# Four graph layers on one core: the joints between the layers, and where the coefficients are made

**Trace summary.** The page is one execution under the profiler, slowest core; times in us unless marked ns, Lnnn a source line. Parts: engine busy times, 40 slices in busy tenths (PEclk is TensorE's granted clock), DMA queues, the critical chain, the costliest instruction groups (busy, mean ns, idle before and its releaser), DMA issues. The chain is left out here.

```text
span 2633.1 us, 57751 instructions
## 1 busy us (share of the span) xinstructions
PE 2121.7 (81%) x13342; PEld 1711.0 (65%) x13342; DVE 2019.7 (77%) x4935; ACT 1730.9 (66%) x4659; POOL 1516.2 (58%) x1992
## 2 busy tenths in 40 slices
PE   3799999999859999836767663699999999999354
PEld 2798999999749999835666663355555555555343
DVE  5597999999827777748999994488887888887432
ACT  1354666665549999837666661688888888886332
POOL 4488766766766666237777764765555555520222
PEclk9899999999969999968888896799999999999655
DMA  3465666666549999836887775455555545543898
GB/s 83 94 182 153 192 187 189 187 180 178 162 136 284 295 288 291 263 104 193 249 246 236 240 234 182 132 156 148 155 158 151 148 145 158 158 134 105 333 409 324
DMA packets 494086, 516.53 MB, mean 196 GB/s; under 512 B 55864, under 2 KB 410688, under 8 KB 493952
## 3 DMA queue, kind: packets, MB, share of 16 engines
q1 hardware_dynamic: 448480, 398.16, 48.2%
q0 software_dynamic: 45472, 116.88, 15.3%
HBM read 335.68 MB, written 179.14 MB: 196 GB/s over the span
## 5 line engine op out<-in xcount | busy, mean ns | idle before, releaser
L904 POOL DMA_INDIRECT wide<-x_w,src_at x392 | 378.2, 965 | 172.1 <-issue 83.9
L833 PE MATMUL psum<-wide,sel 128*128 128x128 f32 x2352 | 428.9, 292 | 23.0 <-POOL sel L803 10.1
L833 PEld LDWEIGHTS psum<-wide,sel 128*128 128x128 f32 x2352 | 358.4, 208 | 29.1 <-issue 15.4
L832 PE MATMUL psum<-w_all,nhT 128*128 128x128 f32 x1568 | 314.0, 283 | 52.8 <-DMA wide<-rows_later 18.9
L832 PEld LDWEIGHTS psum<-w_all,nhT 128*128 128x128 f32 x1568 | 243.1, 196 | 64.0 <-issue 38.9
L1478 POOL DMA_INDIRECT wide<-x_w,src_at x196 | 204.7, 1045 | 84.9 <-issue 45.9
L803 POOL TENSOR_SCALAR sel<-ids,rel_now 128x128 f32<-128x128 f32 x392 | 233.2, 607 | 20.3 <-POOL rel_now L797 10.3
L1244 DVE TENSOR_TENSOR wide<-psum,wide 128x512 f32<-128x512 f32 x294 | 201.0, 684 | 47.7 <-PE psum L833 47.4
L1478 POOL DMA_INDIRECT wide<-x_w,dst_at x196 | 199.8, 1019 | 64.5 <-issue 63.5
L904 POOL DMA_INDIRECT wide<-in_x,src_at x180 | 174.9, 972 | 79.9 <-issue 41.9
L874 DVE BATCH_NORM_STATS2 o_st<-wide 128x6 f32<-128x256 f32 x588 | 205.7, 413 | 0.5 <-DVE wide L1244 0.3
(11 more groups left out here) (183 smaller groups left out, 5685.3 us busy)
## 6 DMA issues: line engine op xcount, KB each, us to landing
wide<-x_w SPq DMA_DIRECT2D x192, 520.0 KB, 20.5
wide<-rows_later SPq DMA_DIRECT2D x1176, 64.0 KB
x_w<-wide SPq DMA_DIRECT2D x98, 520.0 KB
rows_later<-wide SPq DMA_DIRECT2D x147, 256.0 KB
x_w<-wide POOLq DMA_DIRECT2D x49, 520.0 KB
wide<-rows_first SPq DMA_DIRECT2D x392, 64.5 KB
wide<-in_x SPq DMA_DIRECT2D x49, 512.0 KB
out_x<-wide POOLq DMA_DIRECT2D x49, 512.0 KB, 7.4
```

The source lines that it names most:

```text
L832: pe.matmul(o, nhT[:, c, j * P:(j + 1) * P], node_w, start=True, stop=False)
L833: mm = pe.matmul(o, sel[:, c, j, :], win[:, i.phase, c * J + j, 0:D], start=node_w is None, stop=True)
L904: pool.indirect_dma_start(gx_[:, e.phase, k, :], None, x_in, bass.IndirectOffsetOnAxis(src_at[:, a, k:k + 1], 0)).then_inc(ga[a], 16)
```

**Starting point.**

- time, median of 3 runs (lowest to highest): 2636.75 us (2632.92 to 2638.53)
- profiled execution, its own time: 2634.66 us
- its span: 2633.1 us
- TensorE busy (share of the span): 2121.7 us (81%)
- VectorE: 2019.7 us (77%)
- ScalarE: 1730.9 us (66%)
- GpSimd: 1516.2 us (58%)
- HBM traffic: 515 MB, 196 GB/s over the span

**Task.**

```python
h = relu(layernorm(x)); x = x + L0(h, edge_index, edge_type_8)    # 8 relations, mean per relation, root, bias
h = relu(layernorm(x)); x = x + L1(h, edge_index, edge_type_16)   # 2 bases, 16 relations mix them, self_weight
h = relu(layernorm(x)); x = x + L2(h, edge_index, edge_attr_9)    # spherical products, 9 coefficients per edge
h = relu(layernorm(x)); x = x + L3(h, edge_index)                 # attention, GRU cell, batch norm
```

**Modification.** The 16 rounds move from GpSimd to VectorE: five ahead of the plan's work, eleven in the first layer's first edge steps, and their result moves to a place of its own. The weights and mixing coefficients of the third layer (kind 2) are loaded and made in the second layer's (kind 1) first edge steps, the weights in columns of `w_all` behind those of the second layer; the block between the layers goes. In every layer the first row loads, node relus, transposes and, in part, statistics and selections move from behind the first edge steps into them, and the first index copies of the gathers ahead of all gathers. VectorE's wait for the weights at the start of a layer goes.

```diff
+PICK_AT = 23904
+W2_AT = R1 * D
+EARLY_ROUNDS = 5
...
+        def pick_rounds(dve, first, last):
+            acc = coef_1.rearrange("p (t b) -> p t b", b=R1)
+            for r in range(first, last):
+                dve.wait_ge(pick_s, 4 * r + 1)
+                for b in range(R1):
+                    dve.tensor_scalar(chosen[:, :, b], kind16, float(r), types[:, r * R1 + b:r * R1 + b + 1],
+                                      ALU.is_equal, ALU.mult).then_inc(pick_s, 1)
+                dve.wait_ge(pick_s, 4 * r + 3)
+                for b in range(R1):
+                    dve.tensor_tensor(acc[:, :, b], acc[:, :, b], chosen[:, :, b], ALU.add).then_inc(pick_s, 1)
...  # plan block
             def _(sp):
+                sp.dma_start(kind16, type16).then_inc(types_ld, 16)
+                sp.dma_start(types, base_w.broadcast_to([P, N_TYPE16 * R1])).then_inc(types_ld, 16)
                 sp.wait_ge(blank, 2)
...
             def _(dve):
+                dve.memset(coef_1, 0.0).then_inc(pick_s, 1)
+                dve.wait_ge(types_ld, 32)
+                pick_rounds(dve, 0, EARLY_ROUNDS)
                 dve.wait_ge(run_ld, 96)
...  # fused: GpSimd
-                        pool.tensor_copy(src_at[:, a, :], src_of[:, bass.ds(e.value * J, J)]).then_inc(s["index"], 1)
+                        if e.at_least(BUFS):
+                            copy_index(e)
...
+                    for e in range(gathered, BUFS):
+                        copy_index(number(e))
                     for e in range(gathered, GATHERED):
                         gather(number(e))
...
-                        if kind == 0 and isinstance(i.value, int) and i.value < FIRST_STEPS:
-                            pick_type(i.value)
-                        if kind == 0 and isinstance(i.value, int) and FIRST_STEPS <= i.value < LAST:
-                            pick_type(i.value - (LAST - N_TYPE16))
...  # fused: DMA issue
                     for i in range(NODES_AHEAD):
                         load_nodes(number(i))
+                    if kind == 1:
+                        load_next_weights()      # sph, sph_cols, attr, then w0 to w4 in 11 loads
                     for e in range(LEAD):
                         load_kinds(number(e + 2))
                         store_messages(sp, s["msg"], ms, number(e), row_w)
-                    for i in range(AHEAD):
-                        load_rows(sp, s["ndone"], ms, wl, number(i), row_w)
+                        if 2 <= e < 2 + AHEAD:
+                            load_rows(sp, s["ndone"], ms, wl, number(e - 2), row_w)
...  # fused: ScalarE, in the first edge steps
+                        if kind == 0 and 1 <= e.value <= 2:
+                            root_half(act, "n", NT, e.plus(-1))
                         edge_messages(e)
                         edge_evacuate(e.plus(1))
+                        if dense and e.value == 1:
+                            node_relu(number(0))
+                        if dense and e.value == 2:
+                            node_evacuate(number(0), 0)
+                            node_evacuate(number(0), 1)
...  # fused: VectorE
-                    if n_w:
-                        dve.wait_ge(s["w"], 16 * n_w)
...
                         if kind == 0:
                             edge_scales(e.plus(flipped - LEAD + 1))
+                            if e.value < 2:
+                                node_scales(e)
+                            pick_rounds(dve, *((EARLY_ROUNDS + q * (N_TYPE16 - EARLY_ROUNDS) // LEAD)
+                                               for q in (e.value, e.value + 1)))
                         if kind != 0:
                             edge_messages(e)
-                    if kind == 0:
-                        for i in range(2):
-                            node_scales(number(i))
+                        if kind == 1 and e.value == 0:
+                            next_weights()
+                        if kind == 1 and 1 <= e.value <= 3:
+                            next_mix(e.value - 1)
...  # fused: TensorE
                     for e in range(LEAD):
                         edge_products(number(e))
                         edge_transpose(number(e + flipped - LEAD))
-                    if dense:
-                        node_transpose(number(0), 0)
-                        node_transpose(number(0), 1)
+                        if dense and e == 2:
+                            node_transpose(number(0), 0)
+                            node_transpose(number(0), 1)
...  # gated_layer, the DMA issue; index copies, relus, selections and a transpose move in the same way
                     for e in range(LEAD_G):
+                        if 2 <= e < 2 + AHEAD_G:
+                            load_rows(sp, s["agg"], ms, wl, number(e - 2), D)
                         store_messages(sp, s["msg"], ms, number(e), D)
-                    for i in range(AHEAD_G):
-                        load_rows(sp, s["agg"], ms, wl, number(i), D)
...  # between fused("s1", ...) and fused("s2", ...)
-            ld, step, acc = sems("s2_ld", "s2_step", "s2_acc")
-            with nc.Block() as block:
...
-            end_phase()
```

More of the change, by code:

```diff
@@ L126 @@
 AHEAD = 2
+assert LEAD >= AHEAD + 2
 NODES_AHEAD = 3
@@ L162 @@
 GX_AT = 17664
+PICK_AT = 23904
+W2_AT = R1 * D
+assert W2_AT + C_END <= R0 * P
+EARLY_ROUNDS = 5
 class Step:
@@ L473, in build @@
         share_dram = nc.dram_tensor("share", [1, EDGES], F32, kind="Internal").ap()
+        kind16 = wide[:, PICK_AT:PICK_AT + TILES].bitcast(I32)
+        types = wide[:, PICK_AT + TILES:PICK_AT + TILES + N_TYPE16 * R1]
+        first_pick = PICK_AT + TILES + N_TYPE16 * R1
+        chosen = wide[:, first_pick:first_pick + TILES * R1].rearrange("p (t b) -> p t b", b=R1)
+        coef_1 = gx_flat[:, 0:TILES * R1]
+        pick_s = ctx.enter_context(nc.semaphore("pick"))
+        def pick_rounds(dve, first, last):
[8 more added lines that the diff above has]
+                    dve.tensor_tensor(acc[:, :, b], acc[:, :, b], chosen[:, :, b], ALU.add).then_inc(pick_s, 1)
         src_at = sb("src_at", P, BUFS, J, dt=I32)
@@ L477, in build @@
         early = [ctx.enter_context(nc.semaphore(f"early{a}")) for a in range(BUFS)]
-        index_0, shared, turned = sems("plan_index", "plan_shared", "plan_turned")
+        index_0, shared, turned, types_ld = sems("plan_index", "plan_shared", "plan_turned", "plan_types")
         ld, const, step, picked, pe_done = sems("plan_ld", "plan_const", "plan_step", "plan_pick", "plan_pe")
@@ L690, in sorted_program @@
             masked_more = part(R0 * GROUP).rearrange("p (r q) -> p r q", r=R0)
-            kind16, types, picked = part(TILES).bitcast(I32), part(N_TYPE16 * R1), part(TILES * R1)
-            picked = picked.rearrange("p (t b) -> p t b", b=R1)
             assert at[0] <= GX_AT
@@ L846, in fused @@
                          "rel0", "rel1",
-                         "ndone", "res", "xb", "mul", "zero", "types", "pick"]
+                         "ndone", "res", "xb", "mul", "zero", "next_ld", "next_zero", "next_w", "next_mix"]
                 s = dict(zip(names, sems(*[f"{name}_{n}" for n in names])))
@@ L865, in fused @@
                 src_of = src_i if kind == 0 else src_r
+                spread = prod[:, 1, 128:128 + 5 * 32].rearrange("p (k w) -> p k w", k=5)
+                sph_s = prod[:, 1, 0:R2 * 4].rearrange("p (m c) -> p m c", m=R2)
+                cols_s = prod[:, 1, 64:71]
+                w_2 = w_all[:, W2_AT:W2_AT + C_END]
+                at3 = coef[:].rearrange("p (t m) -> p t m", m=R2)
+                mix3 = mix[:].rearrange("p (t c) -> p t c", c=9)
+                pairs = spherical_pairs()
                 row_tile = lambda tab, i: tab[bass.ds(i.value * (NT * P), NT * P), :].rearrange(
@@ L895, in pool_program, with copy_index @@
                 def pool_program(pool):
+                    def copy_index(e):
+                        pool.tensor_copy(src_at[:, e.phase, :], src_of[:, bass.ds(e.value * J, J)]
+                                         ).then_inc(s["index"], 1)
                     def gather(e):
@@ L906, in gather @@
                                                     ).then_inc(ga[a], 16)
[L908 to L920, removed]
                     copied = (s["rel0"], s["rel1"])
@@ L934, in store @@
                         pool.dma_start(row_tile(x_out, i), res[:, i.phase]).then_inc(st[i.phase], 16)
-                    if kind == 0:
-                        pool.memset(coef[:, 0:TILES * R1], 0.0).then_inc(s["pick"], 1)
+                    for e in range(gathered, BUFS):
+                        copy_index(number(e))
                     for e in range(gathered, GATHERED):
@@ L990, in sp_program, with load_next_weights @@
                         load_kinds(number(e))
+                    def load_next_weights():
+                        sp.dma_start(prod[:, 1, 0:R2 * 4], sph.rearrange("p m c -> p (m c)")).then_inc(s["next_ld"], 16)
```

(107 more changed lines are left out.)

**After the run.** The edit saved 2.8% of the run time.

The changed kernel takes 2562.61 us (median; 2557.75 to 2566.37) against 2635.61 us: 73.0 us less. The ratio is 0.9722, with a 95% interval of 0.9698 to 0.9746.

The account below looks back on a forecast made before the run. The prediction held that every engine runs dry at each joint between layers while start-up pieces follow one another. Its terms, 15.5 + 12 - 1.5 + 2.5 + 8 + 8 + 7 + 3 = 54.5 us, less 5, gave 2587 us, range 2568 to 2608.

Parts of the forecast that it names:

- the 5 us: Steps behind the joints: loads and gathers still limit them, so 5 us of the 54.5 us sum would be lost again.
- the weights' wait: Start of a layer: VectorE no longer waits for the weights, counted as 2.5 us saved.
- the four joints: Between edge and node steps: earlier row loads and index copies save 8, 8, 3 and 7 us in layers one to four.
- The step that failed: First layer's joint: row loads, issued only from 105.1 us and taking 9.3 us, now start two edge steps in; 8 us saved.
- The mixing rounds: First layer: moving the rounds off GpSimd ends TensorE waits of 7.4 and 8.9 us; 12 of these 16.3 us counted.
- the plan that five of them delay: VectorE: five rounds sit ahead of the plan and may delay it by 1.5 us; the others fit into its waits.
- The block between the second and third layers: Ahead of the third layer: all engines wait there, so removing it saves about 15.5 us; its moved work is charged nothing.
- The feared other side: Second layer: coefficient and weight loads ahead of message stores hold up every edge step, plan grows; near 2645 us; slower: 0.03.
- The other joints: Second, third and fourth layers: earlier row loads, index copies ahead of gathers, and messages VectorE makes anyway; 8, 3 and 7 us.

**Why the prediction was wrong.**

The kernel became 73.0 us faster (2635.6 to 2562.6 us), where 49 us were forecast, from a sum of 54.5 us with 5 taken off. The direction was right; the time fell out of the range (2568 to 2608) because two terms of the first layer were sized too small and the 5 us were not lost.

- **The main cause of the outcome is the joints between the edge steps and the node steps.** With row loads, node work, index copies and the weights' wait put back in all layers, and the rest of the change kept, only 28.1 us of the 73.0 remained: 44.9 us were lost. The forecast counted 26 us for the four joints (8, 8, 3 and 7) and 2.5 us for the weights' wait. With the rounds' 16.7 and the block's 16.6 us, measured in the same way, that makes 78.2 us, more than the whole: the parts are not independent, as the rounds on VectorE lengthen a joint that is left as it was.
- **The step that failed: "At the first joint the rows were issued only from 105.1 us and took 9.3 us; I count 8 us."** TensorE's distance from the fifth edge product of the first layer to the sixth fell from 25.5 to 9.5 us, by 16.0. The load was one of two chains that ran side by side: rows, then selection; and statistics, root, relu, bias add, then selection. Behind both stood the first node sums, and behind these the next edge product. The forecast priced one link and gave the others no term. In the kernel before, row loads and relus were done within 0.2 us of each other. The 9.3 us are the queue's time for sixteen loads; the eight that the first nodes need were there 6.0 us after the first was issued. With the row loads alone put back behind the edge steps the distance was 23.5 us, with the node work alone 28.6 us, with both 28.5 us (25.5 us in the kernel before, whose mixing rounds run on GpSimd). With the rounds on VectorE, moving the rows alone gains nothing, the node work alone 5.0 us, both 19.0 us. Part of the gain is TensorE's clock: behind its waits the first node sums ran at a granted clock of 0.50 and took 3.55 us, now 1.78 us at 1.00.
- **The mixing rounds: 12 us counted, less 1.5 us for the plan that five of them delay, 10.5 us; 16.5 us measured.** With the rounds alone put back on GpSimd the first layer ended 16.5 us later and the kernel kept 56.3 of the 73.0 us. The mechanism was right, the size was not: the 12 us were a discount on 16.3 us of TensorE's waits, and a row of 3.6 us for GpSimd's selections in the same stretch was left out. All such waits fell from 20.1 to 4.1 us, by 16.0. GpSimd's period, 14.7 us a step with a round against steady steps of 12.68 us, shows that GpSimd held these steps up, but it prices them too high: 2.0 us for each of 16 rounds would be 32 us. The rounds on VectorE alone, with the joints as before, gave 13.9 us: there they stood ahead of the first nodes' statistics, and the distance at the first joint grew to 28.6 us.
- **The block between the second and third layers: 15.5 us counted, right in size.** Put back, it took 15.2 us in the trace (12.9 net of the next item), and the kernel lost 16.6 us in the medians. Its loads and VectorE instructions in the second layer's edge steps were charged with nothing and cost that layer's first node step 2.3 us. The feared other side, message stores held up at every step, did not come: the second layer's node steps took 339.2 us in the trace, before 346.0.
- **The start: 2.5 us for the weights' wait, less the same 1.5 us for the plan, 1.0 us counted; 2.2 us measured.** The first edge product starts at 55.2 instead of 57.5 us. The plan grew by 1.4 us (the first layer's first weight load starts at 47.8 instead of 46.4 us), about as counted; that leaves 3.6 us for the weights' wait.
- **The other joints: 8, 3 and 7 us counted for the second, third and fourth layer.** Between the traces before and after: second layer 6.5 us, fourth 9.3 us; with the joints undone, 9.3 and 10.7 us came back there. For the block and the third layer's joint together 18.5 us were counted and 16.7 us measured. What row loads, node work and index copies each gave in these layers no run tells apart.
- **The 5 us taken off for limits behind the joints: not lost.** From step 12 to step 39 of the first layer the changed kernel leads by 29.1 us throughout.

The Trainium skill ("Perfetto Trace Analysis", Optimization Strategy) advises to interleave regimes that lean on different engines, and to trace a gap on the limiting engine back to the semaphore or semaphores it waits on and the instruction that updates them. The traces agree with the first (the joint's 25.5 us became 9.5). For the second, this gap had to be traced along two chains, which ended within 0.2 us of each other: with the row loads alone moved early it was still 28.6 us.

**What to carry to other kernels.**

Where a pipeline is filled before its steady steps, price the joint as a distance on the limiting engine, from the last filling step's work to the first steady step's, and take off what a steady step needs; don't price it by the longest single load in it. List every chain that must end before the first steady step, since moving one leaves the others. And before work is moved off an engine, add up every row of the limiting engine's waits that it can end, those without a recorded releaser too, and don't discount the sum without a reason: here such waits fell by 16.0 us, and the move was worth 16.5 us. The engine's own period per step against the kernel's shows where it sets the pace, not what it costs.

**What the runs showed of the hardware.**

The same mixing round is much dearer on GpSimd. A compare-and-multiply (128x196 f32 from int32) took 969 ns on GpSimd with the rounds put back there, and 319 ns on VectorE in the changed kernel (medians of 32); an add of two 128x196 f32 operands 692 and 363 ns. The Trainium skill ("GPSIMD Engine Reference", 3.1 Elementwise) states that an add of two operands, at 2048 elements, is 1.96 times slower on GpSimd; the runs here, at 196, show 1.9. The Trainium skill also calls operations of one input roughly line-rate there (same page, 4.1 Engine selection); the compare-and-multiply, with one tensor input, took 3.0 times as long here, and for this operation the measurement decides. It has two arithmetic steps and reads int32; which of its features makes it dear no run here separates.
